# Two rounds of attention and feed-forward on one core: memsets behind the second unit's normalisation, a semaphore for each head's maxima, and auxiliary steps in other places

## What was changed

- **Memsets.** POOL's memsets of v_aug and of rows of aug stand behind normalise_rows of unit 1 instead of inv_std of unit 0; DVE's two memsets of rows of aug stand behind mean_var of unit 1 instead of the normalisation of unit 0.
- **Maxima.** max_in has one semaphore for each head instead of one for each group. SP issues the heads in the order 1, 0, 3, 2, in which pass 2 uses them, and pass 2 waits ahead of each head's first product. ACT waits for all four before it overwrites nmax_t. `late` is gone: SP issues all four for the last unit too.
- **Places.** PE: oproj from step 10 to 9, xn_t from 6 to 3, the second onat from 7 to 6. ACT: xn_t with it. DVE: first_stats and mean_var of x into slot 3, add_attn and stats of x_mid into slot 0, mean_var of x_mid one step ahead. POOL: inv_std and normalise_rows of x to steps 0 and 6 of slot 0, inv_std of x_mid from step 4 to 3, rest(u+1, 0, 0) ahead of a mask, two more rests one step ahead.
- **keep_warm.** 3, 3, 3, 3, 6, 4 ahead of the first pass 1 become 1, 1, 1, 1, 0, 8; four are added in the tail; oproj of unit 14 goes ahead of a pass 2.

```diff
@@ -43,6 +43,8 @@
+P2_HEADS = [1, 0, 3, 2]
+
@@ -52,10 +54,10 @@
 ROUNDS = [
-    [(4, "max_t", -1, 3), (8, "attn_t", -2, 0), (10, "oproj", -2, 0)],
-    [(4, "max_t", 0, 0), (6, "xn_t", 2, 0), (9, "fx_t", -2, 0), (11, "fk", -2, 0)],
+    [(4, "max_t", -1, 3), (8, "attn_t", -2, 0), (9, "oproj", -2, 0)],
+    [(3, "xn_t", 2, 0), (4, "max_t", 0, 0), (9, "fx_t", -2, 0), (11, "fk", -2, 0)],
     [(1, "fr", -2, 0), (4, "max_t", 0, 1), (8, "fv", -2, 0), (11, "qproj", 2, 0)],
-    [(2, "onat", -1, 0), (4, "max_t", 0, 2), (7, "onat", -1, 1), (9, "kproj", 2, 0), (11, "vproj", 1, 0)],
+    [(2, "onat", -1, 0), (4, "max_t", 0, 2), (6, "onat", -1, 1), (9, "kproj", 2, 0), (11, "vproj", 1, 0)],
 ]
@@ -193,7 +195,7 @@
 terms_out = sem("terms_out")
-max_in = [sem(f"max_in{g}") for g in range(GROUPS)]
+max_in = [[sem(f"max_in{g}_{j}") for j in range(GH)] for g in range(GROUPS)]
 made = {n: sem(f"made_{n}") for n in PER_UNIT}
@@ -251,10 +253,6 @@
-def late(v, g):
-
-    return v == UNITS - 1 and g >= 2
-
@@ -331,13 +329,9 @@
         sp.wait_ge(taken["max_t"], due(sp, v * 4 + (g + 1)))
-        for par in range(2):
-            row = HALF * par + MAX_ROW
-            if par and late(v, g):
-                break
-            for jj in range(2):
-                src = nmax_t[6 * par + 3 * jj:6 * par + 3 * jj + PARTS, :]
-                sp.dma_start(aug[row:row + PARTS, 0, 2 * g + jj, :], src).then_inc(max_in[g], 16)
+        for j in P2_HEADS:
+            row, at = HALF * (j % 2) + MAX_ROW, 6 * (j % 2) + 3 * (j // 2)
+            sp.dma_start(aug[row:row + PARTS, 0, 2 * g + j // 2, :], nmax_t[at:at + PARTS, :]).then_inc(max_in[g][j], 16)
@@ -396,13 +390,13 @@
                 pe.wait_ge(part1, side + 1)
-                keep_warm(3)
+                keep_warm(1)
                 pe.wait_ge(part2, side + 1)
-                keep_warm(3)
+                keep_warm(1)
             pe.wait_ge(operands_set, 4)
-            keep_warm(6)
+            keep_warm(0)
             pe.wait_ge(terms_out, 16 * len(TERM_RUNS))
-            keep_warm(4)
+            keep_warm(8)
         if i == 0:
@@ -421,8 +415,8 @@
             return
-        if i == 0:
-            pe.wait_ge(max_in[g], due(pe, (v + 1) * (16 * 4)))
+        if i < GH:
+            pe.wait_ge(max_in[g][P2_HEADS[i]], (v + 1) * 16)
         n = GROUPS * P2_UNITS
@@ -592,6 +586,7 @@
         shared_round(UNITS - 1, "max_t", 3)
+        keep_warm(4)
         pass2(UNITS - 1, 2, 5)
@@ -600,8 +595,8 @@
         times_v(UNITS - 1, 1, 3)
+        shared_round(UNITS - 2, "oproj", 0)
         pass2(UNITS - 1, 2, 10)
-        shared_round(UNITS - 2, "oproj", 0)
         pass2(UNITS - 1, 2, 11)
@@ -706,14 +701,10 @@
             if active(w):
-                act.wait_ge(max_in[k0], due(act, (w + 1) * (16 * 4)))
+                for j in range(GH):
+                    act.wait_ge(max_in[k0][j], (w + 1) * 16)
             act.wait_ge(made[name], due(act, v * 4 + (k + 1)))
             act.copy(nmax_t[:, :], src.bitcast(BF16)[0:4 * PARTS, 0:SEQ]).then_inc(taken[name], 1)
-            if late(v, k):
-                act.wait_ge(taken[name], v * 4 + (k + 1))
-                for jj in range(2):
-                    act.dma_start(aug[HALF + MAX_ROW:2 * HALF, 0, 2 * k + jj, :],
-                                  nmax_t[6 + 3 * jj:6 + 3 * jj + PARTS, :]).then_inc(max_in[k], 16)
         elif name == "attn_t":
@@ -773,11 +764,11 @@
                         cast_part(u + 1, 0, 0)
+                    if i == 3:
+                        take(u + 2, "xn_t", 0)
                     if i == 4:
...
                         cast_part(u + 1, 0, 1)
-                    if i == 6:
-                        take(u + 2, "xn_t", 0)
                     if i == 8:
@@ -889,6 +880,11 @@
         last.then_inc(ln_mv[which], 1)
+        if v == 1 and which == 0:
+            for par in range(2):
+
+                ones = slice(HALF * par + HALF // 2, HALF * (par + 1))
+                dve.memset(aug[ones, 1, :, :].rearrange("p a n -> p (a n)").bitcast(F32), TWO_MINUS_ONES).then_inc(operands_set, 1)
@@ -933,11 +929,6 @@
             normalise(v, 0, x_at(v), t)
-        if v == 0 and t == TILES - 1:
-            for par in range(2):
-
-                ones = slice(HALF * par + HALF // 2, HALF * (par + 1))
-                dve.memset(aug[ones, 1, :, :].rearrange("p a n -> p (a n)").bitcast(F32), TWO_MINUS_ONES).then_inc(operands_set, 1)
@@ -992,33 +983,32 @@
                 if s == 0:
-                    if i == 1:
-                        mean_var(u + 2, 0)
                     if i == 7:
...
                         first_normalise(u + 2, 3)
-                if s == 1:
-                    if i == 0:
+                    if i == 9:
                         add_attn(u - 2)
+                    if i == 11:
                         stats(u - 2, 1, x_mid, 0)
...
                         stats(u - 2, 1, x_mid, 3)
-                    if i == 2:
+                if s == 1:
+                    if i == 1:
                         mean_var(u - 2, 1)
+                    if i == 5:
+                        first_rest(u + 1, 0, 0)
                     if i == 6:
-                        first_rest(u + 1, 0, 0)
-                    if i == 7:
                         normalise(u - 2, 1, x_mid, 0)
...
                         first_rest(u + 1, 1, 0)
-                    if i == 10:
+                    if i == 9:
                         first_rest(u + 1, 1, 1)
@@ -1030,11 +1020,13 @@
                         divide(u - 1, 1)
-                    if i == 11:
+                    if i == 7:
                         first_stats(u + 3, 0)
...
                         first_stats(u + 3, 3)
+                    if i == 9:
+                        mean_var(u + 3, 0)
@@ -1132,7 +1124,20 @@
         pool.tensor_tensor(rstd[which][:, :], ve[which][:, :], mhalf[:, :], ALU.pow).then_inc(ln_rstd[which], 1)
-        if v == 0 and which == 0:
+
+    def normalise_rows(v, which, t):
+
+        if not active(v) or (v, which) in ((0, 0), (UNITS - 1, 1)):
+            return
+        x = x_mid[:, :] if which else x_at(v)
+        if t == 0:
+            pool.wait_ge(made["fx_t" if which else "xn_t"], v)
+            pool.wait_ge(ln_nmean[which], v + 1)
+            pool.wait_ge(ln_rstd[which], v + 1)
+        tile = slice(t * P, (t + 1) * P)
+        pool.tensor_scalar(xn[which][:, tile], x[:, tile], nmean[which][:, t:t + 1], rstd[which][:, t:t + 1],
+                           ALU.add, ALU.mult).then_inc(ln_done[which], 1)
+        if v == 1 and which == 0 and t == TILES - 1:
             pool.memset(v_aug[:, :, :, :, :, :], 0.0).then_inc(zeroed, 1)
@@ -1141,19 +1146,6 @@
-
-    def normalise_rows(v, which, t):
-
-        if not active(v) or (v, which) in ((0, 0), (UNITS - 1, 1)):
-            return
-        x = x_mid[:, :] if which else x_at(v)
-        if t == 0:
-            pool.wait_ge(made["fx_t" if which else "xn_t"], v)
-            pool.wait_ge(ln_nmean[which], v + 1)
-            pool.wait_ge(ln_rstd[which], v + 1)
-        tile = slice(t * P, (t + 1) * P)
-        pool.tensor_scalar(xn[which][:, tile], x[:, tile], nmean[which][:, t:t + 1], rstd[which][:, t:t + 1],
-                           ALU.add, ALU.mult).then_inc(ln_done[which], 1)
@@ -1200,21 +1192,21 @@
                 if s == 0:
+                    if i == 0:
+                        inv_std(u + 2, 0)
                     if i == 2:
...
                         mask(u - 1, 1, 3)
-                        inv_std(u + 2, 0)
                     if i == 6:
                         mask(u - 1, 2, 0)
-                    if i == 9:
-                        mask(u - 1, 2, 1)
-                    if i == 10:
                         normalise_rows(u + 2, 0, 0)
...
                         normalise_rows(u + 2, 0, 3)
+                    if i == 9:
+                        mask(u - 1, 2, 1)
                     if i == 11:
@@ -1224,22 +1216,19 @@
                         mask(u - 1, 2, 3)
-                    if i == 4:
                         inv_std(u - 2, 1)
...
                         normalise_rows(u - 2, 1, 3)
+                        rest(u + 1, 0, 0)
                     if i == 6:
                         mask(u - 1, 3, 0)
-                        rest(u + 1, 0, 0)
-                    if i == 7:
                         rest(u + 1, 0, 1)
...
                         mask(u - 1, 3, 1)
-                    if i == 10:
                         rest(u + 1, 1, 1)
```

More of the change, by code:

```diff
@@ L1134, in inv_std @@
                 pool.tensor_tensor(rstd[which][:, :], ve[which][:, :], mhalf[:, :], ALU.pow).then_inc(ln_rstd[which], 1)
-                if v == 0 and which == 0:
-                    pool.memset(v_aug[:, :, :, :, :, :], 0.0).then_inc(zeroed, 1)
-                    pool.wait_ge(zeroed, 4)
-                    for par in range(2):
-                        rows = slice(HALF * par + HALF // 2, HALF * (par + 1))
```

(13 more changed lines are left out.)

## The computation

```python
x = x + _L0_attn_a_ref(_layernorm(x, axis=-1), WQ, WK, WV, WO)
x = x + _L0_ffn_ref(_layernorm(x, axis=-1), W_r, W_k, W_v, mu_r, mu_k)
x = x + _L0_attn_b_ref(_layernorm(x, axis=-1), W_q, W_k, W_v, W_o)
x = x + _L0_ffn_ref(_layernorm(x, axis=-1), W_r, W_k, W_v, mu_r, mu_k)
# attention: softmax(q @ k.T * scale, causal) @ v, then the output projection
# ffn: sigmoid(xr @ W_r.T) * (relu(xk @ W_k.T) ** 2 @ W_v.T), xr and xk mixed from x and x of the row before
```

## The kernel as it stood

| | us |
|---|---|
| median of three runs | 715.6 (713.41 to 716.73) |
| the profiled execution | 714.67 |
| its span | 712.9 |
| PE busy | 636.9 (89%) |
| DVE, ACT, POOL busy | 534.0, 500.4, 458.8 |

### Profiler output for the unedited kernel

How to read it: one execution, slowest core, us unless ns; L and a number is a source line. 1 busy time by engine, 2 the same in 40 slices (tenths; PEclk the granted TensorE clock), 3 DMA queues, 4 the chain that set the end, 5 groups by cost and what they waited for, 6 DMA issues and landing times.

```text
span 712.9 us, 17058 instructions
## 1 busy us (share of the span) xinstructions
PE 636.9 (89%) x5507; PEld 297.4 (42%) x5507; DVE 534.0 (75%) x2443; ACT 500.4 (70%) x1074; POOL 458.8 (64%) x850
## 2 busy tenths in 40 slices
PE   5889898989899999979798998989989799898887
PEld 2323344445444444434343443534444344444235
DVE  4298796978979797959779596887959779587512
ACT  2247877787878787767776786777767678686661
POOL 7054648474766757595976869588685866735442
PEclk9869999999999999999999998999989999999999
DMA  7531413223141413332243332234232142311031
GB/s 217 156 99 60 135 48 122 59 66 100 44 133 48 135 47 114 75 96 82 59 134 77 112 77 64 96 77 134 76 112 71 32 134 76 123 43 42 3 89 30
DMA packets 52440, 62.38 MB, mean 87 GB/s; under 512 B 5120, under 2 KB 38784, under 8 KB 52224
## 3 DMA queue, kind: packets, MB, share of 16 engines
q1 hardware_dynamic: 51512, 60.50, 28.7%
q10 hardware_dynamic: 840, 0.80, 0.3%
HBM read 29.03 MB, written 27.26 MB: 79 GB/s over the span
## 4 chain that ended last, share of the span: by engine, by line
PE 45%; POOL 23%; DVE 9%; ACT 8%; issue 7%; SPq 4%; DMA 2%; ACTq 1%; POOLq 0%; DVEq 0%
PE pv L448 12%; PE p L416 9%; DVE spill L867 5%; POOL xn L1155 5%; PE p L432 5%; PE shared L529 4%; POOL probs L1122 4%; POOL rstd L1134 3%; PE shared L476 3%; SPq L340 3%; ACT probs L664 3%; POOL qk_rot L1171 3%; POOL qk_rest L1167 3%; PE shared L496 2%; DMA aug<-nmax_t 2%
## 5 line engine op out<-in xcount | busy, mean ns | idle before, releaser
L867 DVE CUSTOM_DVE_ANT_0 spill<-p,causal 128x128 bf16<-128x128 f32 (+3 forms) x1024 | 439.5, 486 | 123.2 <-PE p L416 121.7
L664 ACT ACTIVATE probs<-p 128x512 f32<-128x512 f32 (+2 forms) x768 | 362.6, 527 | 68.0 <-PE p L432 58.8
L416 PE MATMUL p<-aug 61*128 61x128 bf16 (+3 forms) x1024 | 224.3, 311 | 19.2 <-DVE rmax L867 18.0
L432 PE MATMUL p<-aug 64*128 64x512 bf16 (+3 forms) x1024 | 220.5, 309 | 9.1 <-DMA aug<-nmax_t 4.3
L1122 POOL TENSOR_SCALAR_AFFINE_SELECT probs<-probs 128x512 f32<-128x512 f32 x256 | 164.1, 653 | 75.6 <-ACT probs L664 75.5
L448 PE MATMUL pv<-probs,v_aug 128*32 128x512 f32 (+3 forms) x2048 | 195.5, 455 | 0.0
L416 PEld LDWEIGHTS p<-aug 61*128 61x128 bf16 x1024 | 69.3, 95 | 175.3 <-DVE rmax L867 111.4
L432 PEld LDWEIGHTS p<-aug 64*128 64x128 bf16 x1024 | 71.5, 95 | 33.8 <-ACT probs L664 16.6
L867 DVE DVE_READ_ACCUMULATOR2_ANT rmax<- 128x1 f32 x1024 | 85.0, 83 | 0.0
L448 PEld LDWEIGHTS pv<-probs,v_aug 128*32 128x32 f32 x2048 | 40.9, 109 | 52.1 <-issue 35.4
L1096 POOL CAST nmax_p<-rmax 128x16 bf16<-128x16 f32 x64 | 13.7, 214 | 66.5 <-DVE rmax L867 66.0
(11 more groups left out here) (95 smaller groups left out, 672.5 us busy)
## 6 DMA issues: line engine op xcount, KB each, us to landing
aug<-terms SPq DMA_DIRECT2D x128, 192.0 KB, 3.4
terms<-parts SPq DMA_DIRECT2D x31, 384.0 KB, 2.9
terms<-parts SPq DMA_DIRECT2D x31, 256.0 KB, 3.1
qk_sw<-qk SPq DMA_DIRECT2D x16, 256.0 KB, 3.9
aug<-nmax_t SPq DMA_DIRECT2D x252, 3.0 KB
terms<-parts SPq DMA_DIRECT2D x31, 128.0 KB, 2.9
x_sb<-in_x SPq DMA_DIRECT2D x7, 256.0 KB, 7.3
out<-x_sb SPq DMA_DIRECT2D x7, 256.0 KB, 3.2
```

The source lines that it names most:

```text
L416: last = pe.matmul(out[:, n_, :], aug[row:row + MAX_ROW, 0, pair, qt * P:(qt + 1) * P], aug[row:row + MAX_ROW, 1, pair, 0:length], start=T ...
L432: last = pe.matmul(p2[:, i % RING, m * width:(m + 1) * width], aug[row:row + HALF, 1, pair, kt * P:(kt + 1) * P], aug[row:row + HALF, 0, p ...
L664: act.activation(dst, src, ACT.Exp).then_inc(exp_done, 1)
L867: last = dve.tensor_tensor_reduce(out=spill[:, g % 2, GH * P * (qt * (qt + 1) // 2) + j * length:GH * P * (qt * (qt + 1) // 2) + (j + 1) * ...
```

## A guess before measuring

PE was taken to bound the kernel, busy 636.9 of 712.9 us, leaving its idle time or half-clock work to win. 12.2 + 3.0 + 2.2 + 4.7 + 3.5 = 25.6 us off 714.67 gives 689.1; range 678 to 704.

## Measured

Faster: a run takes 3.3% less time than it did.

The changed kernel takes 691.08 us (median of four runs, 691.02 to 692.13) against 714.5 for the kernel before on the same chip: a ratio of 0.9674, 95% interval 0.9642 to 0.9705, faster. The profiled execution took 691.02 us with a span of 689.2, 23.7 us less than the 712.9 before.

What follows compares the result with a forecast made beforehand.

Steps and rivals of the forecast that it cites:

- Second layer, 12.2: Seven second-layer units: POOL normalises x earlier, in a stretch where it waited; 1.74 us each, 12.2 us gained.
- The step about ACT and xn_t: Second layer: max_t waits for ACT's copy of xn_t, 1.03 us earlier; 0.66 us of transposes already done; together 1.7.
- upper bound: Second layer: 7 x 3.01 = 21.1 us if it falls to the first layer's period; half-clock stretches left to it.
- that rival: Second layer: ACT takes POOL's place, max_t leaves only 1.03 us per rotating unit, first layer nothing; 697 us, chance 0.15.
- First layer, 3.0: Six units without an xn-then-rotation chain: earlier add_attn, statistics and rests let 0.5 us each through; 3.0 us gained.
- PE's ring stall: Around add_attn: the same DVE work in another place moves PE's stall and does not remove it.
- I cost this at nothing: Slots 3 and 0: the earlier statistics and inv_std that pay for the earlier xn were put at no cost.
- The rival that had DVE stand at add_attn: Slower: DVE stands for oproj, oproj for ACT's copy of attn_t; at 2.2 us a unit 720 us; chance 0.05.
- Maxima by head, 2.2: PE's waits for the DMAs of maxima, three up to 120 us, all go with waits by head; 2.2 us gained.
- Start, 4.7: Up to pass 1: memsets behind unit 1 give 2.6 us, ten fewer keep_warm multiplies 2.2; together 4.7 us.
- DVE's memsets might block POOL: Start: DVE's memsets block POOL's normalisation beside them; 2.7 us less gain, 692 us, chance 0.06.
- Tail, 3.5: Last unit: ACT's DMA issues go, 3.2 us; half-clock stretches shorten by 1.2, keep_warm adds 0.9; 3.5 us gained.

Runs made afterwards that it cites:

- one_wait: Changed kernel with PE again waiting for all four heads' maxima ahead of a group's first multiply; 698.29 us.
- the two runs: Changed kernel with the memsets alone back ahead of unit 1's normalisation, 694.36 us; changed kernel with the 25 warm-up multiplies again, 692.94 us.
- tail_old: Changed kernel with its tail as before (ACT issues two DMAs, no added keep_warm, oproj of unit 14 back), separate head waits kept; 694.4 us.
- add_step10: Changed kernel with add_attn alone one step later, behind the row maximum of step 10, oproj still behind step 9; 690.69 us.
- xnt_back: Changed kernel with xn_t alone behind max_t again, at step 6 on PE and ACT, POOL's normalisation still early; 689.6 us.

## Review

### Why the prediction was right, and where it wasn't

The forecast was 689.1 us and the time 691.08, inside the 684 to 695 that went with the forecast and the wider 678 to 704. Three of the five terms came out near their size, one has the wrong sign, and the one for the maxima can't be read off as a gain; that they make a good sum is partly luck.

- **Second layer, 12.2: right in mechanism, and near in size.** The period fell to 40.30 (forecast 40.2), 1.6 us a unit for 1.74; the seven intervals fell by 12.4, of which the two long units of the kernel before are some 2.4 more than that and the last interval 1.4 less. That POOL's xn moved into an idle stretch is the gain by elimination: with xn_t put back, units at full clock still last 40.28, with the statistics put back 40.39, and with all of the chain put back 41.7. POOL's step was not put back alone. The step about ACT and xn_t was wrong in detail. The 0.66 us of transposes out of the way gave nothing by themselves; what the early xn_t kept was the clock, which the prediction left to its upper bound. ACT did take part of POOL's place, as that rival said, but for 0.4 us a unit (2.9 us in seven waits).
- **First layer, 3.0: wrong.** It lost 0.53 a unit. The size for add_attn and the rests was right, 38.44 measured where 38.4 was forecast, once the chain is undone. The way there was not quite: PE's ring stall (its wait for a row maximum), which was to move and not to shrink, went from 1.09 us to 0.74, and 0.19 of waiting for POOL's xn ahead of fx_t went. The step that failed is "I cost this at nothing", for the chain of u+2. xn_t's place was weighed for the second layer, where max_t waited for POOL anyway; in the first, beside the early add_attn, it stands ahead of a max_t that is otherwise issued without a wait, and costs 0.81, with the statistics 0.20. Without the early add_attn the chain costs nothing there (38.92 against 38.91): the zero failed because both moves meet in one stretch. The rival that had DVE stand at add_attn named the right place (0.93 us a unit), but that wait does not set the unit.
- **Maxima by head, 2.2: not measured as a gain.** The stretch where it was to come out got 1.8 us shorter with all moves together. The waits were priced by their own length. Put back into the changed kernel they cost 7.2 us, as the clock is lower around them too (0.57 in one such window); but the changed kernel comes to them in another state: the kernel before had 2.2 us of them, one_wait has 3.6.
- **Start, 4.7: 5.1 by the two runs**, 6.3 in the two profiled executions, of which up to 2.0 depend on when x lands. The split was 3.3 and 1.9 where 2.6 and 2.2 were forecast. That DVE's memsets might block POOL is refuted: beside them POOL's reciprocal root took 1.02 us and its xn 1.74, as in x_mid's normalisations (1.01 and 1.74 at 183.46 and 184.68). POOL's timeline of the changed kernel:

```profile
10.00 1.02 POOL L1126 TENSOR_TENSOR rstd<-ve,mhalf 128x4 f32<-128x4 f32 x1
11.23 1.74 POOL L1138 TENSOR_SCALAR xn<-x_sb,nmean,rstd 128x128 f32<-128x128 f32 x4 [0.22 <-POOL rstd L1126]
```

  The first clause of the Trainium skill's page "SBUF — State Buffer", section "Who interferes with whom", which the prediction draws on, agrees with that.
- **Tail, 3.5: 4.5** in the profile, 3.3 by tail_old's median. The prediction put all of it on ACT's issues and the half-clock stretches behind them. The issues alone are 2.4; some 2.2 go with the place of oproj, alone or together with them, which it had no term for. That keep_warm adds little (0.7, forecast 0.9) held.

Undone one at a time the parts give 10.0 - 2.2 + 7.2 + 3.3 + 1.9 + 3.3 = 23.5 us of the 23.4; as the chain and add_attn depend on one another, so close a sum is chance. The second onat and the rests, which moved too, were not tried alone.

### What to carry to other kernels

Cost a moved step in every stage that it runs in: a place that fills a hole in one layer can stand in the queue of another, and here the same move was worth +14.7 and -4.0 us in the two measured stretches, the second only beside another move. When two moves touch the same stretch, measure them crossed; undoing one alone put the blame on add_attn. Look in the trace whether an edit took away the wait that it was meant to; add_step10 only split it. Price a PE wait not by its length alone but also by the multiplies behind it at half clock, and read that from the granted clock of the stretch; here it was nearly as much again as the wait (3.2 us behind 3.6).

### What the runs showed that was not expected

- A place of xn_t that moves no work forward is worth 4.8 us through the clock alone: three of xnt_back's seven waits of 1.25 us ahead of fx_t have a slow fk behind them (3.35 us for 1.96 in the one shown), none of the changed kernel's seven of 0.5 us has.
- DVE is slower beside POOL's memsets. In the changed kernel DVE scales the feed-forward weights beside them; POOL's timeline, then DVE's:

```profile
15.62 3.65 POOL L1145 MEMSET aug<- 32x2048 f32 x2
19.33 1.14 POOL L1148 MEMSET v_aug<- 128x512 f32 x2
```

```profile
18.18 1.12 DVE L1034 TENSOR_SCALAR not_mu<-mu 128x2 f32<-128x2 f32 x1
19.34 0.60 DVE L1039 TENSOR_SCALAR w_mix<-w_ffn,mu 128x128 f32<-128x128 f32 x1
```

Before, with no memset beside them, the same two took

```profile
22.22 0.15 DVE L1042 TENSOR_SCALAR not_mu<-mu 128x2 f32<-128x2 f32 x1
22.41 0.29 DVE L1047 TENSOR_SCALAR w_mix<-w_ffn,mu 128x128 f32<-128x128 f32 x1
```

The Trainium skill's page "SBUF — State Buffer", section "Who interferes with whom", names tensor_scalar among the operations that can take the port pair which DVE shares with GpSimd; these rows agree; the slow one of 1.12 us ends at 19.30, when POOL's second memset does (19.27). Nobody waited for the result here.
